# Two graph-attention layers with routed experts: the first mask added by VectorE instead of by products, classes from a comparison, gate exponentials by ScalarE, and new stage orders

### What is the reference?

```python
# layer 0, attention, one head
scores = jnp.einsum('bqd,bkd->bqk', Q, K) / scale
mask = (connectivity == 0).astype(scores.dtype) * -1000000000.0
alpha = jax.nn.softmax(scores + mask, axis=-1)
H = jnp.einsum('bqk,bkd->bqd', alpha, V)
h = _layernorm(_swish(H), ln1_w, ln1_b)
h = jnp.einsum('bad,od->bao', h, W1) + b1
h = _layernorm(_swish(h), ln2_w, ln2_b)
h = jnp.einsum('bad,od->bao', h, W2) + b2
return _layernorm(h, lnf_w, lnf_b)
...
# layer 0, experts: one of 8 per token
H = jax.nn.gelu(xf @ W1 + b1, approximate=False)
probs = jax.nn.softmax((H @ Wg + bg) / TEMP, axis=-1)
assign = jnp.argmax(probs, axis=-1)
for e in range(Wd.shape[0]):
    y = H @ Wd[e] + bd[e]
    sel = (assign == e)[:, None]
    out = out + jnp.where(sel, probs[:, e:e + 1] * y, 0.0)
...
# layer 1, attention, four heads of 32 features
scores = jnp.where(adj | eye, q @ k * scale, min_val)   # per head
out = relu((softmax(scores) @ v) @ Wo + bo)
...
# layer 1, experts: the two best of 8 per token
probs = jax.nn.softmax(xf @ gate_w + gate_b, axis=-1)
top2_vals, top2_idx = jax.lax.top_k(probs, 2)
cw = jnp.zeros((N, Ee)).at[jnp.arange(N)[:, None], top2_idx].add(top2_vals)
# out = sum over e of cw[:, e] * (gelu(xf @ w1[e] + b1[e]) @ w2[e] + b2[e])
```

### What was edited?

- gnn0's scores are products alone. A new VectorE stage, masked, computes -1e9 times the missing edges plus the scores into SBUF (scored); max and prob read that tile. The next scores wait for masked instead of prob.
- gnn0's best logit comes from one reduction over the bank; the difference to it is compared with zero and multiplied by 7, 6, ..., 0 (code), and the maximum of that is the class, counted from the last expert. The copy pick and the index search are gone in gnn0.
- gnn1 keeps pick, top and index; its class is the product of the two indices, each plus 64, compared with a table of such products (pair_code).
- The exponentials of the logit differences come from ScalarE's Exp (gate_exp), in place of a tanh, a subtraction, a reciprocal and a product. gnn1's two gates take fewer steps.
- The base of the ranks starts at each class's first slot, so the sum over the one-hot row is the slot.
- All orders (STAGES, STEP) are new. The expert phases' code is the same but for the constants of the plan.

```diff
     "L1_ffn_gate_w", "L1_ffn_gate_b", "L1_ffn_W1", "L1_ffn_b1", "L1_ffn_W2", "L1_ffn_b2",
 ]
 
-STEP = {"gnn0": 897, "gnn1": 1062}
+STEP = {"gnn0": 897, "gnn1": 1070}
 STAGES = {
     "gnn0": {
-        "mask": ("POOL", 8396, 9034), "ln0_stats": ("DVE", 8460, 8363), "ln0_aggr": ("DVE", 8706, 8558),
-        "ln0_prep": ("DVE", 8721, 9119), "ln0_pow": ("POOL", 9489, 9291), "ln0_apply": ("DVE", 9586, 10098),
...
-        "qk_copy": ("ACT", 10699, 10777), "scores": ("PE", 10831, 10840), "max": ("DVE", 11151, 11178),
-        "prob": ("ACT", 11190, 11455), "v": ("PE", 11315, 11418), "v_copy": ("ACT", 11452, 11557),
-        "prob_turn": ("PE", 11578, 11609), "prob_copy": ("ACT", 11579, 11643), "rden": ("DVE", 11693, 11798),
...
+        "xn_turn": ("PE", 11400, 11541), "xn_copy": ("ACT", 11462, 11717), "qk": ("PE", 11968, 12092),
+        "qk_copy": ("ACT", 11986, 12139), "scores": ("PE", 12198, 12184), "masked": ("DVE", 12379, 12557),
+        "max": ("DVE", 12554, 12653), "v": ("PE", 12624, 12969), "prob": ("ACT", 12743, 12864),
+        "v_copy": ("ACT", 12834, 13036), "prob_turn": ("PE", 12965, 13070), "prob_copy": ("ACT", 13007, 13071),
+        "mix": ("PE", 13008, 13205), "rden": ("DVE", 13164, 13190), "attention": ("DVE", 13242, 13390),
...
+        "hid0": ("PE", 16972, 17256), "hid1": ("PE", 16992, 17410), "gelu0": ("ACT", 17104, 17321),
+        "gelu1": ("ACT", 17105, 17411), "hid2": ("PE", 17214, 17411), "gelu2": ("ACT", 17222, 17502),
+        "hid3": ("PE", 17226, 17535), "gelu3": ("ACT", 17227, 17630), "logits": ("PE", 17678, 17712),
+        "logit_copy": ("ACT", 17684, 17808), "logit_turn": ("PE", 17708, 17885), "top": ("DVE", 17968, 18028),
+        "diff": ("DVE", 18008, 18111), "code": ("DVE", 18117, 18182), "number": ("DVE", 18152, 18371),
+        "gate_exp": ("ACT", 18168, 18279), "onehot": ("DVE", 18188, 18428), "ranks": ("PE", 18311, 18429),
+        "sum": ("DVE", 18621, 18665), "place": ("DVE", 18622, 18521), "rank_base": ("DVE", 18799, 18605),
...
+        "max1": ("DVE", 8756), "prob1": ("ACT", 8758), "max0": ("DVE", 8832), "max3": ("DVE", 8852),
+        "v": ("PE", 8908), "v_copy": ("ACT", 8909), "prob0": ("ACT", 8954), "prob3": ("ACT", 9142),
+        "max2": ("DVE", 9171), "prob2": ("ACT", 9231), "prob_turn0": ("PE", 9279), "prob_copy0": ("ACT", 9280),
+        "prob_turn3": ("PE", 9290), "prob_copy3": ("ACT", 9291), "rden": ("DVE", 9482), "rden_spread": ("POOL", 9644),
+        "prob_turn1": ("PE", 9678), "prob_copy1": ("ACT", 9683), "prob_turn2": ("PE", 9684),
+        "rden_turn": ("PE", 9697), "prob_copy2": ("ACT", 9795), "rden_copy": ("DVE", 9966), "mix": ("PE", 9998),
+        "attention": ("DVE", 10143), "linear": ("PE", 10153), "residual": ("DVE", 10425),
...
+        "logit_turn": ("PE", 11825), "pick": ("DVE", 12043), "top": ("DVE", 12228), "index": ("DVE", 12299),
+        "number": ("DVE", 12300), "diff": ("DVE", 12315), "pair": ("DVE", 12379), "onehot": ("DVE", 12450),
+        "ranks": ("PE", 12465), "gate_exp": ("ACT", 12609), "place": ("DVE", 12638), "rank_base": ("DVE", 12661),
+        "sum": ("DVE", 12908), "swap": ("DVE", 12950), "rank_own": ("DVE", 12956), "rest": ("DVE", 12981),
+        "weigh": ("DVE", 13010), "slot": ("DVE", 13015), "gates": ("DVE", 13026), "scatter0": ("POOL", 13027),
+        "scatter1": ("POOL", 13682), "scatter2": ("POOL", 13684), "scatter3": ("POOL", 13747),
     },
...
+EXPS = ("prob", "prob0", "prob1", "prob2", "prob3", "gate_exp")
...
-            fixed(pool.memset(no_number[:, :, :], 0))
-            fixed(pool.memset(one_each[:, :, :], 1.0))
-            fixed(pool.memset(base[:, :], 0.0))
+            fixed(pool.memset(pair_from[:, :, :], PAIR_FROM))
+            fixed(pool.iota(from_last[:, :, :], [[0, TILES], [-1, EXPERTS]], base=EXPERTS - 1, channel_multiplier=0,
+                            allow_small_or_imprecise_dtypes=True))
+            for low in range(EXPERTS - 1):
+                at = low * (2 * EXPERTS - 1 - low) // 2
+                n = EXPERTS - 1 - low
+                fixed(pool.iota(pair_code[:, :, at:at + n], [[0, TILES], [PAIR_FROM + low, n]],
+                                base=(PAIR_FROM + low) * (PAIR_FROM + low + 1), channel_multiplier=0,
+                                allow_small_or_imprecise_dtypes=True))
+            for to in (base, base_start):
+                fixed(pool.iota(to[:, :], [[cap, PAIRS]], base=0, channel_multiplier=0, allow_small_or_imprecise_dtypes=True))
+            fixed(pool.iota(count_from[:, :], [[0, 1]], base=P - 1, channel_multiplier=-cap, allow_small_or_imprecise_dtypes=True))
...
                 if stage == "mask":
                     p.wait_adj(pool, g)
-                    p.wait(pool, "scores" if name == "gnn0" else "mask_self", g - EDGE_BUFS)
+                    p.wait(pool, "masked" if name == "gnn0" else "mask_self", g - EDGE_BUFS)
...
                 elif stage == "scores" and not two:
-                    p.wait(pe, "mask", g)
                     p.wait(pe, "qk_copy", g)
-                    p.wait(pe, "prob", g - 1)
+                    p.wait(pe, "masked", g - 1)
                     to = bank[SCORE_BANK[name][0]]
-                    for j in range(3):
-                        pe.matmul(to[:, :], far0[:, j, :], flat(no_edge[g % EDGE_BUFS][:, :, :]), start=j == 0, stop=False)
                     for t in range(TILES):
                         last = pe.matmul(to[:, t * P:(t + 1) * P], qT[g % 2][:, t * P:(t + 1) * P],
-                                         xnT[g % 2][:, t * P:(t + 1) * P], start=False, stop=t == TILES - 1)
+                                         xnT[g % 2][:, t * P:(t + 1) * P], start=True, stop=True)
                     last.then_inc(done, 1)
                 elif stage == "scores":
...
                 elif stage == "logit_turn":
                     p.wait(pe, "logit_copy", g)
+                    p.wait(pe, "pick" if two else "diff", g - 1)
                     pe.transpose(into[:, B_TURNED:B_TURNED + P], logitT[g % 2][:, :], ident[:, :]).then_inc(done, 1)
...
                     p.wait(act, "max", g)
                     p.wait(act, "prob_turn", g - 2)
                     for t in range(TILES):
-                        last = act.activation(prob[g % 2][:, 0, t, :], bank[SCORE_BANK[name][0]][:, t * P:(t + 1) * P], ACT.Exp,
+                        last = act.activation(prob[g % 2][:, 0, t, :], scored[g % 2][:, t, :], ACT.Exp,
                                               bias=far[g % 2][:, 0, t:t + 1], accum_out=den[g % 2][:, 0, t:t + 1])
                     last.then_inc(done, 1)
...
-                elif stage == "gate_tanh":
+                elif stage == "gate_exp":
                     p.wait(act, "diff", g)
-                    p.wait(act, "ex", g - 2)
-                    act.activation(t_half[g % 2][:, :, :], ediff[g % 2][:, :, :], ACT.Tanh, scale=0.5).then_inc(done, 1)
+                    p.wait(act, "gates" if two else "weigh", g - 2)
+                    act.activation(t_ex[g % 2][:, :, :], ediff[g % 2][:, :, :], ACT.Exp).then_inc(done, 1)
...
-                    needs = ACT.Gelu if stage.startswith("gelu") else ACT.Exp if stage.startswith("prob") and "copy" not in stage else table
+                    needs = ACT.Gelu if stage.startswith("gelu") else ACT.Exp if stage in EXPS else table
...
-                i0, i1 = idx[j][:, :, 0], idx[j][:, :, 1]
+                logits = into[:, B_TURNED:B_TURNED + P].rearrange("p (t e) -> p t e", t=TILES)[:, :, 0:EXPERTS]
                 if stage == "pick":
                     p.wait(dve, "logit_turn", g)
-                    dve.tensor_copy(logit[j][:, :, :], into[:, B_TURNED:B_TURNED + P]
-                                    .rearrange("p (t e) -> p t e", t=TILES)[:, :, 0:EXPERTS]).then_inc(done, 1)
+                    dve.tensor_copy(logit[j][:, :, :], logits).then_inc(done, 1)
+                elif stage == "top" and two:
+                    p.wait(dve, "pick", g)
+                    for t in range(TILES):
+                        last = dve.max(top[j][:, t, :], logit[j][:, t, :])
+                    last.then_inc(done, 1)
                 elif stage == "top":
-                    p.wait(dve, "pick", g)
-                    for t in range(TILES):
-                        last = dve.max(top[j][:, t, :], logit[j][:, t, :])
-                    last.then_inc(done, 1)
+                    p.wait(dve, "logit_turn", g)
+                    dve.tensor_reduce(best[j][:, :], logits, AX.X, ALU.max).then_inc(done, 1)
                 elif stage == "diff":
                     p.wait(dve, "top", g)
-                    p.wait(dve, "gate_tanh", g - 2)
-                    dve.tensor_tensor(ediff[j][:, :, :], top[j][:, :, :],
-                                      top[j][:, :, 0:1].to_broadcast((P, TILES, EXPERTS)), ALU.subtract).then_inc(done, 1)
+                    p.wait(dve, "gate_exp", g - 2)
```

(146 more changed lines are left out.)

27 lines of the change are left out of this document (6 added, 21 removed), and 25 rows, old and new, of the table STAGES.

### What does the profiler show before the change?

The page is one execution under the profiler, slowest core; times in us unless marked ns, Lnnn a source line. Parts: engine busy times, 40 slices in busy tenths (PEclk is TensorE's granted clock), DMA queues, the critical chain, the costliest instruction groups (busy, mean ns, idle before and its releaser), DMA issues.

```text
span 1603.5 us, 51461 instructions
## 1 busy us (share of the span) xinstructions
PE 1413.0 (88%) x12839; PEld 1155.7 (72%) x12901; DVE 1277.3 (80%) x6574; ACT 1202.4 (75%) x3844; POOL 1065.7 (66%) x1207
## 2 busy tenths in 40 slices
PE   3599999999986799999769999999997399999997
PEld 2467777777763799999746666666665299999997
DVE  4599999999987466666448888888888388898886
ACT  1599999999994455555469999999996177777675
POOL 4368898988878354555435777777775276777675
PEclk9899999999999899999979999999999599999999
DMA  6934353343101222222211222222220322222221
GB/s 162 272 93 120 96 144 95 116 123 97 44 28 51 65 71 72 72 70 70 81 41 50 62 62 62 63 62 64 61 62 26 83 62 65 68 68 62 62 68 25
DMA packets 160787, 125.10 MB, mean 78 GB/s; under 512 B 18454, under 2 KB 145219, under 8 KB 159479
## 3 DMA queue, kind: packets, MB, share of 16 engines
q1 hardware_dynamic: 136884, 76.99, 17.8%
q0 software_dynamic: 18624, 42.65, 8.9%
q10 hardware_dynamic: 4994, 2.18, 0.7%
HBM read 76.54 MB, written 55.80 MB: 83 GB/s over the span
## 4 chain that ended last, share of the span: by engine, by line
PE 54%; ACT 24%; issue 11%; DVE 5%; DMA 2%; SPq 2%; POOL 1%; ACTq 1%; DVEq 0%; POOLq 0%
PE bank L865 17%; PE bank L879 15%; ACT prob L946 8%; PE bank L686 4%; PE bank L800 4%; ACT z_ln L972 4%; ACT probT L917 3%; PE bank L745 2%; ACT kT L917 2%; PE bank L850 2%; PE bank L810 2%; PE bank L696 2%; PE bank L740 2%; ACT xnT L917 1%; ACT L1036 1%
## 5 line engine op out<-in xcount | busy, mean ns | idle before, releaser
L1025 ACT ACTIVATE z1T<-bank,cols 128x128 f32<-128x128 f32 x776 | 221.8, 368 | 144.0 <-PE bank L865 143.8
L621 POOL DMA_INDIRECT sorted_gnn<-y_out,slot x256 | 263.8, 1031 | 61.1 <-issue 52.4
L641 POOL DMA_INDIRECT x<-yb,x_res x135 | 132.7, 983 | 137.5 <-DVE yb L1386 126.9
L641 POOL DMA_INDIRECT out<-yb,x_res x155 | 156.4, 1009 | 97.3 <-PE bank L865 50.2
L879 PE MATMUL bank<-w_down,z1T 128*128 x1552 | 206.0, 276 | 0.7 <-ACT z1T L1025 0.6
L598 POOL TENSOR_TENSOR rstd_ln<-ve_ln,half_neg 128x4 f32<-128x4 f32 x160 | 165.8, 1045 | 60.0 <-DVE ve_ln L1108 58.9
L879 PEld LDWEIGHTS bank<-w_down,z1T 128*128 128x128 f32 x1552 | 189.0, 192 | 1.2 <-issue 1.1
L946 ACT ACTIVATE prob<-bank,far 128x128 f32<-128x128 f32 x512 | 184.1, 403 | 3.2 <-DVE far L1245 3.2
L1364 DVE SCALAR_TENSOR_TENSOR x_res<-down_b,x_res 128x128 f32<-128x128 f32 x445 | 166.5, 374 | 23.6 <-issue 23.1
L1025 ACT ACTIVATE z2T<-bank,cols 128x128 f32<-128x128 f32 x384 | 109.6, 368 | 61.6 <-PE bank L865 61.6
L865 PE MATMUL bank<-sw,f_w 128*128 128x128 f32 x1080 | 145.1, 278 | 0.4 <-DVE sw L1371 0.4
(11 more groups left out here) (250 smaller groups left out, 3955.1 us busy)
## 6 DMA issues: line engine op xcount, KB each, us to landing
x_res<-sorted_gnn SPq DMA_DIRECT2D x290, 66.5 KB
adj_in<-in_adj SPq DMA_DIRECT2D x64, 256.0 KB, 3.3
x_in<-in_x SPq DMA_DIRECT2D x32, 256.0 KB, 3.5
x_plus<-lnf_b SPq DMA_DIRECT2D x8, 1024.0 KB, 5.6
x_plus<-in_x POOLq DMA_DIRECT2D x8, 1024.0 KB
x_res<-x_plus SPq DMA_DIRECT2D x32, 256.0 KB, 4.0
x_in<-x SPq DMA_DIRECT2D x32, 256.0 KB, 3.0
sorted_gnn<-y_out,slot POOLq DMA_INDIRECT x256
```

What stands on the lines that cost most here:

```text
L621: pool.indirect_dma_start(sorted_rows[name], bass.IndirectOffsetOnAxis(slot[g % 2][:, t:t + 1], 0), y[:, t, :], None).then_inc(scattered[g ...
L641: pool.indirect_dma_start({"exp0": x2, "exp1": out_rows}[phase], bass.IndirectOffsetOnAxis(row_in[b % ROW_BUFS][:, TOKEN:TOKEN + 1].bitcas ...
L1025: last = act.activation(hb[b % 3][:, c, :], bank[2 + b % 3][:, c * P:(c + 1) * P], ACT.Gelu, bias=cols[:, bass.ds(at, 1)] if two else cols ...
```

### What were the times without the change?

| | before |
|---|---|
| median of 3 runs | 1606.06 us (1603.76 to 1606.62) |
| the profiled execution's own time | 1605.33 us |
| its span | 1603.5 us |
| TensorE (PE) busy | 1413.0 us, 88% |
| VectorE (DVE) busy | 1277.3 us, 80% |
| ScalarE (ACT) busy | 1202.4 us, 75% |
| GpSimd (POOL) busy | 1065.7 us, 66% |

### What did the forecast say?

The prediction took TensorE, VectorE and ScalarE all to bound the first attention phase, with ScalarE the floor afterwards and its ediff wait winnable in the second. Sum: 1606 - 13 - 6 - 1 = 1586 us, range 1562 to 1604.

### Faster or slower?

About level: a run takes 0.41% less time than it did.

The changed kernel takes 1597.89 us (median of 8, 1596.68 to 1600.67) against 1605.0 us before (8 runs beside it): ratio 0.9959, 95% interval 0.9948 to 0.997. That is 7 us faster where 20 was forecast. Behind the small sum stand two large parts of opposite sign: gnn0 became slower, gnn1 much faster.

A forecast was written before the change was run, and what follows sets the result against it.

The forecast's parts named there:

- gnn0's floor falls by 0.8 us, and about half is won, 13 us.: First attention phase: ScalarE becomes the floor, 0.8 us below today; half expected, 0.4 us per group, 13 us in 32 groups.
- TensorE loses 0.60 us per group.: First attention phase: dropping the mask products takes 0.60 us per group from TensorE, leaving 13.05.
- VectorE loses a net 1.25 us.: First attention phase: removed searches, reciprocal and small steps, less masked sum and class code, net -1.25 us per group, leaving 12.45.
- ScalarE keeps 13.1 us.: First attention phase: ScalarE's work per group stays 13.1 us, with an exponential in place of tanh.
- No further table load.: First attention phase: the new order puts the gate's exponential next to prob, so ScalarE needs no further table load.
- The ends of both phases: 1 us.: Ends of both attention phases: a shorter routing chain saves 1 us.
- gnn1: 0.2 of at most 0.64 us per group.: Second attention phase: of ScalarE's wait for ediff, 0.64 us per group, 0.2 is won, 6 us in all.
- The fear that it would only be moved to the gap between scores and prob: Second attention phase: exponential leaves the gap between scores and prob, where the scores' products must still be waited for; unsized.
- its 1.7 us: Second attention phase: VectorE loses some nine small steps and the reciprocal, 1.7 us per group, but isn't the bound.
- The rival named ahead, "the new orders bring in-order waits of 0.3 us per group in both phases", 1625 us: Both attention phases: badly interleaved scores-to-prob chain adds 0.3 us per group beyond returned work, 1625 us; slower given 0.08.

### Why was the prediction wrong?

The forecast was 1586 us, 20 us faster; measured were 7 us (ratio 0.9959). Both of its main terms missed, on opposite sides: the first attention phase, gnn0, was to win 13 us and lost 16; the second, gnn1, was to win 6 and won over 20. That the direction and the range came out right is the luck of the two misses cancelling. gnn0's term was worked out from the work of the engines as if the new order of the stages were as good as the old; gnn1's looked at one wait in the order and took a third of it.

**Main cause.** Up to exp0's first row load 16 us were lost, and from there to exp1's 24 won. The period of a group went from 13.81 to 14.35 us in gnn0 and from 13.10 to 12.37 in gnn1. In gnn0 the new order costs more than the removed work gives back: with the mask put back on TensorE, so that TensorE and ScalarE have very nearly the work of before and VectorE less, the new order needs 14.86 us per group. Moving the mask gives 0.51 back (14.35). Of the 1.05 us between 14.86 and 13.81, 0.6 to 0.7 are one place of the order: with ScalarE's ln2_apply of odd groups put ahead of the z1 copy that it stood behind (the copy that takes TensorE's transpose of z1 out of its bank), and nothing else changed, the kernel took 1579.63 us (ratio 0.985) at 13.75 us per group; with the mask on TensorE the same move gave 14.86 to 14.16. The remaining 0.35 us (14.16 against 13.81) wasn't separated into order and gate form. The old order is no better for the new stages, though: with gnn0 in it, the changed kernel took 1623.55 us, 15.16 us per group, for a reason that stays open. So what costs here is how an order fits its stages, and not that it is new. In gnn1 nearly the whole gain hangs on the order: the changed kernel with gnn1 in the order of before took 1619.4 us, 13.07 us per group against 13.10 before the change. The new order with gnn1's old gate steps was not run.

- **"gnn0's floor falls by 0.8 us, and about half is won, 13 us."** This step failed. It took for granted that the new order keeps TensorE and VectorE nearly as full as the old one (98 and 99%); the period rose by 0.54 us instead of falling by 0.4, and they fell to 91 and 93%. TensorE stood 1.41 us and ScalarE 1.08 us once in two groups, each in its order behind a stage that the other wasn't done with. The busy shares of the kernel before can't show such a stop. The new table has it: z1_copy (ACT, 14196, 14173) and ln2_apply (ACT, 15269, 15093). With 897 added for the odd group, and taken modulo the 1794 of two groups, z1_copy of the even and ln2_apply of the odd group both stand at 1638, the copy first.
- **"TensorE loses 0.60 us per group."** The size was right: its busy time per group went from 13.56 us (314.32 of 320 us, 120 to 440 us, at 13.81) to 12.89 (287.45 of 320 at 14.35). In time, putting the three products back cost 0.51 us per group in the changed order, and 0.41 with the stage moved.
- **"VectorE loses a net 1.25 us."** Mis-sized: its busy time per group went from 13.66 us (316.56 of 320 us at 13.81) to 13.27 (295.99 of 320 at 14.35), 0.39 less. The small steps and three of the four maximum searches were priced at 0.17 us each, near their mean duration, but neighbours overlap: after the change the steps below start at 225.25, 225.34, 225.46 and 225.55 us, 0.1 us apart, and before it four maximum searches took 0.35 us together. The masked sum, 0.68 us, was priced rightly. With VectorE at 93% no run shows that this miss cost time.

```profile
236.23 0.35 DVE L1139 MAX8 top<-logit 128x8 f32<-128x8 f32 x4
```

```profile
225.25 0.17 DVE L1163 TENSOR_REDUCE gsum<-t_ex 128x4 f32<-128x32 f32 x1
225.34 0.17 DVE L1199 TENSOR_REDUCE slot<-ranks 128x4 int32<-128x32 f32 x1
225.46 0.18 DVE L1168 RECIPROCAL y_out<-gsum 128x4 f32<-128x4 f32 x1
225.55 0.68 DVE L1235 TENSOR_TENSOR hn<-bank,rden 128x512 f32<-128x512 f32 x1
```

- **"ScalarE keeps 13.1 us."** Nearly: prob reads SBUF now instead of the bank, and a tile of it takes 0.39 us from start to start instead of 0.34 (below, before at 242 us, after at 249 us), 0.17 us per group. In the kernel with the stage moved ScalarE does 13.26 us of work per group (308.48 of 320 us at 13.75). The floor was therefore 0.55 us below the old period, not 0.8; 0.1 of the difference is the old period, taken as 13.9 from a count of groups where the starts give 13.81.

```profile
242.01 0.36 ACT L938 ACTIVATE prob<-bank,far 128x128 f32<-128x128 f32 x1
...
242.35 0.37 ACT L938 ACTIVATE prob<-bank,far 128x128 f32<-128x128 f32 x1
```

```profile
248.76 0.39 ACT L928 ACTIVATE prob<-scored,far 128x128 f32<-128x128 f32 x1
...
249.14 0.39 ACT L928 ACTIVATE prob<-scored,far 128x128 f32<-128x128 f32 x1
...
249.53 0.39 ACT L928 ACTIVATE prob<-scored,far 128x128 f32<-128x128 f32 x1
```

  The Trainium skill's page VectorE: DVE Perf Modes, section The TRN2 errata, has ScalarE's fixed part as 224 cycles from SBUF and 172 from PSUM; by an estimate from that page's figures, 52 cycles at the 1.2 GHz it names are 43 ns. The trace agrees, with 0.04 to 0.05 us per tile.
- **"No further table load."** Right where it counts, one load per group (22 in the 320 us with 22 groups), wrong at the end of gnn0: with no prob left, each gate exponential between gelus switches the table, seven loads behind the last attention stage instead of two. From there to exp0's first row takes 61.0 us against 57.7. With the stage moved there are the same seven loads and it takes 58.4, so how much of the 3.3 us is the loads' stays open.
- **"The ends of both phases: 1 us."** The end of gnn0 grew by those 3.3 us; that of gnn1, from its last attention to exp1's first row load, shrank from 37.2 us to 35.9. Together 2 us lost where 1 was to be won.
- **"gnn1: 0.2 of at most 0.64 us per group."** The mechanism fits what the runs show, the size was too small: ScalarE's wait for ediff, 0.64 us, went whole with the new order, and the group became 0.73 us shorter, with ScalarE at 98%. No run moved the gate exponential alone, so the rest of that order's part in it is open. The fear that it would only be moved to the gap between scores and prob didn't come true. That VectorE's lighter gate isn't what counts in gnn1 was right, though not its 1.7 us: with it and the old order VectorE's work per group fell from 11.63 us (88.80 of 100 us at 13.10) to 10.89 (83.33 of 100 at 13.07), 0.74 less; the group took 13.07 us, and ScalarE again waited 10.3 us for 18 ediffs.

- **The rival named ahead, "the new orders bring in-order waits of 0.3 us per group in both phases", 1625 us, was given 0.08 for slower.** Its mechanism came true in gnn0, at almost twice that size (0.54 us per group beyond what the removed work returned), and the opposite happened in gnn1. Both orders had been changed as much as the work, and the forecast gave them 0 in gnn0 beyond an even split of the floor's gain, which is the gap in it.

### What carries over to other kernels?

In a kernel whose engines run fixed interleaved orders at over 90% busy, a change of order is a change of its own, and can outweigh the work that is removed: look in the two orders for a copy that waits for one engine with, just behind it, the stage that the same engine needs next. Busy shares that fall while the time rises (here TensorE's from 98% to 91%) are a reason to look for engines that wait for each other; here the list of waits named the pair, and moving one stage ahead of the waiting one won 18 us, more than twice the whole change. Going back to the old order is no such cure: with the new stages it was slower still (15.16 us per group against 14.35). Price small VectorE steps by the distance between their starts (here 0.1 us), not by their mean duration (0.17).

### What did the hardware show?

- A switch of ScalarE's table cost 1.4 us: the load takes 1.28 us, from 502.45 to 503.73, between the end of a gelu at 502.44 (probT's line) and the start of the exponential at 503.75. The start of that exponential is 2.00 us behind the gelu's, while instructions without a load between them overlap: the gelu at 500.45 and the copy behind it start 0.58 us apart.

```profile
500.45 0.69 ACT L907 ACTIVATE probT<-bank,cols 128x512 f32<-128x512 f32 x1 [0.28 <-PE bank L789]
501.03 0.59 ACT L907 ACTIVATE z2T<-bank 128x512 f32<-128x512 f32 x1
501.75 0.69 ACT L907 ACTIVATE probT<-bank,cols 128x512 f32<-128x512 f32 x1
502.45 1.28 ACT L1026 ACT_TABLE_LOAD   x1
503.75 0.23 ACT L984 ACTIVATE t_ex<-ediff 128x32 f32<-128x32 f32 x1
```

  The Trainium skill's page ScalarE: Activation LUTs, section What ACT_TABLE_LOAD costs, gives about 1283 ns for the load, which the trace shows, and a drain of about 1380 ns with it, 2.66 us together; here a switch took 1.4 us (2.00 us from start to start less the 0.58 us without a load), and the measurement decides.
- Moving a 128x512 sum from TensorE to VectorE (0.60 us of products against a sum of 0.68 us) paid 0.4 to 0.5 us per group, although ScalarE also became 0.17 us slower by it.
